# Mixture-of-experts tail of a perceiver block: the routing calculation in small pieces, list entries by rank, and the expert with most blocks numbered last

**Trace summary.** How to read it: one execution, slowest core, us unless ns; L and a number is a source line. 1 busy time by engine, 2 the same in 40 slices (tenths; PEclk the granted TensorE clock), 3 DMA queues, 4 the chain that set the end, 5 groups by cost and what they waited for, 6 DMA issues and landing times.

```text
span 893.4 us, 16409 instructions
## 1 busy us (share of the span) xinstructions
PE 832.3 (93%) x3984; PEld 603.9 (68%) x3985; DVE 437.1 (49%) x1158; ACT 353.2 (40%) x768; POOL 324.7 (36%) x434
## 2 busy tenths in 40 slices
PE   5999999999999986856999999999999999999982
PEld 4355655665555655645888778888888888888862
DVE  4454656665556657683333553462347333643351
ACT  2334344434434344111122344463357333643351
POOL 1000000000000000057770235766666666666632
PEclk9999999999999997978899999999999999999997
DMA  9887767777678741105112465788569865786652
GB/s 320 295 296 294 265 247 293 291 296 275 242 283 296 279 141 36 47 25 189 48 48 71 152 211 101 134 228 199 109 114 264 215 126 105 185 239 116 111 125 35
DMA packets 42665, 164.04 MB, mean 184 GB/s; under 512 B 8848, under 2 KB 9104, under 8 KB 35856
## 3 DMA queue, kind: packets, MB, share of 16 engines
q1 hardware_dynamic: 24240, 125.40, 38.8%
q0 software_dynamic: 18400, 38.35, 22.1%
HBM read 131.27 MB, written 32.46 MB: 183 GB/s over the span
## 4 chain that ended last, share of the span: by engine, by line
PE 86%; DVE 6%; DMA 3%; ACT 2%; issue 2%; POOL 1%; SPq 0%; DVEq 0%; ACTq 0%; POOLq 0%
PE psQ L1622 15%; PE psR L1622 15%; PE psO L1622 15%; PE psO L1488 6%; PE psS L1481 6%; PE psR L1474 5%; PE psA L1462 5%; PE psQ L1474 5%; PE psB L1636 2%; PE psB L1462 2%; PE psS L1534 2%; PE psO L1550 2%; PE psS L1519 2%; DMA xraw<-xT_dram 1%; DMA raw<-in_ew_dram 1%
## 5 line engine op out<-in xcount | busy, mean ns | idle before, releaser
L1622 PE MATMUL psQ<-wts,xh 128*128 (+1 forms) x424 | 140.6, 413 | 4.4 <-DVE wts L1108 2.6
L572 POOL TENSOR_TENSOR rstd<-veps,minus_half 128x1 f32<-128x1 f32 x48 | 26.4, 551 | 316.2 <-DVE veps L960 316.2
L1622 PE MATMUL psO<-wts,h_hi_T 128*128 (+1 forms) x420 | 131.1, 394 | 11.0 <-DVE h_lo_T L1094 8.4
L1622 PE MATMUL psR<-wts,xh 128*128 (+1 forms) x416 | 135.4, 407 | 0.7 <-issue 0.7
L634 POOL DMA_INDIRECT out_dram<-acc,idxs x73 | 117.4, 1608 | 36.2 <-POOL idxg L627 20.8
L1094 DVE TENSOR_TENSOR h_lo_T<-psB,h_hi_T 128x256 fp32r<-128x256 f32 x105 | 44.4, 423 | 132.3 <-ACT h_hi_T L824 132.3
L1622 PEld LDWEIGHTS psO<-wts,h_hi_T 128*128 128x128 f32 x420 | 79.1, 189 | 28.7 <-DVE h_lo_T L1094 7.4
L1622 PEld LDWEIGHTS psQ<-wts,xh 128*128 128x128 f32 x424 | 78.6, 195 | 20.1 <-issue 5.4
L1622 PEld LDWEIGHTS psR<-wts,xh 128*128 128x128 f32 x416 | 75.7, 191 | 16.7 <-issue 2.8
L1622 PE MATMUL psQ<-wts,xl 128*128 (+1 forms) x212 | 84.8, 400 | 0.0
L1622 PE MATMUL psO<-wts,h_lo_T 128*128 (+1 forms) x210 | 83.1, 396 | 0.0
(11 more groups left out here) (252 smaller groups left out, 1350.2 us busy)
## 6 DMA issues: line engine op xcount, KB each, us to landing
ctxT_sb<-in_ctxT_dram SPq DMA_DIRECT2D x16, 2048.0 KB, 8.1
ctx_sb<-in_ctx_dram SPq DMA_DIRECT2D x16, 2048.0 KB, 7.7
raw<-in_ew_dram SPq DMA_DIRECT2D x16, 1536.0 KB
acc<-in_x_dram SPq DMA_DIRECT2D x16, 256.0 KB, 8.1
mask_bias<-mask_dram SPq DMA_DIRECT2D x32, 128.0 KB, 2.9
xn_dram<-xn SPq DMA_DIRECT2D x16, 256.0 KB, 6.0
xT_dram<-xT SPq DMA_DIRECT2D x16, 256.0 KB, 2.3
xraw<-xT_dram SPq DMA_DIRECT2D x16, 256.0 KB, 2.6
```

What stands on the lines that cost most here:

```text
L1622: ins = pe.matmul(ps[:], a[:, c], w(c), start=first and k == 0, stop=last and k == 3 * chunks - 1)
```

**Old kernel.**

| | before |
|---|---|
| time, median of 3 | 895.13 us (893.61 to 897.14) |
| the profiled execution: its own time, its span | 895.02 us, 893.4 us |
| mean granted clock of TensorE | 0.974 |
| PE busy, DVE busy, ACT busy, POOL busy | 832.3, 437.1, 353.2, 324.7 us |
| PE busy in 365 to 425 us of the span | 15.29, 12.09 and 13.05 us in three stretches of 20 us |
| PE busy in 425 to 500 us | 20.00, 20.00 and 35.00 us in stretches of 20, 20 and 35 us |

**Task.**

```python
x = x + xattn(layernorm(x), ctx, ctx, mask)
x = x + attn(layernorm(x), Wq, bq, Wk, bk, Wv, bv)
x = x + ffn(layernorm(x), ...)

def ffn(x):                                # x: 2048 x 512
    scores = sigmoid(x @ router_weight.T)  # 16 experts in 4 groups
    sc = scores + e_bias
    ...                                    # best 2 groups, in them the best K = 4 experts: tidx
    tw = take_along_axis(scores, tidx, axis=1)
    tw = tw / (sum(tw, axis=1) + 1e-20) * 2.5
    routed = sum over the 4 experts e of a row:  tw * (silu(x @ gate_w[e].T) * (x @ up_w[e].T)) @ down_w[e].T
    shared = (silu(x @ sh_gate_w.T) * (x @ sh_up_w.T)) @ sh_down_w.T
    return routed + shared
```

**Change tried.** The finals are cut into small functions, and `dve_shared` gets four places for them in each tile instead of two; they go over tiles 1 to 9 instead of 1 to 3. Slots, addresses and entries are made rank by rank, and GpSimd writes the list by rank, each rank as soon as it is there (`F_RANK`). The tables are complete at step 104 in tile 9, and SP loads the first two experts behind tile 9 instead of tile 3. The expert with most blocks (of equal ones the first) is found, and the table `lower`, which says which expert stands ahead of which, is changed so that this expert's blocks come behind all others. The count of blocks comes from a sum of its own. The list is read back into the buffer from which it was initialised.

```diff
-        F_ADDR = 43
-        F_TABLE = F_ADDR + 42
+        F_RANK = (38, 46, 63, 78)
+        F_TABLE = 104
...
-        list_sb = sb("list_sb", [P, NB, 2], I32)
+        list_sb = list_init
...
             for t in range(YR):
                 sp_shared(t, t % 2, True, rows_freed)
+            for t in range(YR, NT - SPLIT_TILES - 2):
+                sp_shared(t, t % 2, True)
             sp.wait_ge(finals_step, F_TABLE)
             load_expert(0)
             load_expert(1)
-            with sp.Fori(2, NT // 2 - 1) as k:
+            with sp.Fori(NT // 2 - SPLIT_TILES // 2 - 1, NT // 2 - 1) as k:
                 for q in range(2):
                     sp_shared(2 * k + q, q, True)
...
-            pool.wait_ge(finals_step, F_ADDR)
-
-            for t in range(NT):
-                for r in range(K):
-                    pool.indirect_dma_start(out=list_dram, out_offset=bass.IndirectOffsetOnAxis(ap=addr[:, t, r:r + 1], axis=0),
+            for r in range(K):
+                pool.wait_ge(finals_step, F_RANK[r])
+                for t in range(NT):
+                    pool.indirect_dma_start(out=list_dram, out_offset=bass.IndirectOffsetOnAxis(ap=addr[:, r, t:t + 1], axis=0),
                                             in_=entry[:, t, r, :], in_offset=None).then_inc(listed, 16)
...
+            def largest():
+
+                step(dve.scalar_tensor_tensor(out=size_key[:], in0=nblk[:], scalar=float(E), in1=iota_b[:, 0:E], op0=ALU.mult, op1=ALU.subtract))
+                step(dve.tensor_reduce(out=size_max[:], in_=size_key[:], axis=AX.X, op=ALU.max))
+                step(dve.tensor_scalar(is_largest[:], size_key[:], size_max[:], None, ALU.is_ge))
+                step(dve.tensor_scalar(not_largest[:], size_key[:], size_max[:], None, ALU.is_lt))
+
+            def largest_last():
+
+                step(tt(lower[:], lower[:], is_largest[:].unsqueeze(2).to_broadcast([P, E, E]), ALU.max))
+                step(tt(lower[:], lower[:], not_largest[:].unsqueeze(1).to_broadcast([P, E, E]), ALU.mult))
+
+            def first_blocks():
+                step(dve.tensor_reduce(out=n_blocks[:], in_=nblk[:], axis=AX.X, op=ALU.add))
                 step(tt(nb_cmp[:], lower[:], nblk[:].unsqueeze(1).to_broadcast([P, E, E]), ALU.mult))
                 step(dve.tensor_reduce(out=first_blk[:], in_=nb_cmp[:], axis=AX.X, op=ALU.add))
...
             def dve_shared(t, q, more, pieces=None, part=None, routed=None):
                 h_mul(NSH * t, 0, silu_ready, h_ready, HT_done, False)
                 add_shared(t - 1, 1 - q)
+                if pieces and pieces[0]:
+                    pieces[0]()
                 h_lo(NSH * t, hh_ready, hl_ready)
                 if more:
                     x_lo(t + 1, 1 - q)
...
-                if pieces:
-                    pieces[0]()
+                if pieces and pieces[1]:
+                    pieces[1]()
                 h_mul(NSH * t + 1, 1, silu_ready, h_ready, HT_done, False)
+                if pieces and pieces[2]:
+                    pieces[2]()
...
                 h_lo(NSH * t + 1, hh_ready, hl_ready)
...
-                if pieces:
-                    pieces[1]()
+                if pieces and pieces[3]:
+                    pieces[3]()
...
-            dve_shared(1, 1, True, (finals_totals, blocks_positions))
-            dve_shared(2, 0, True, (slots_01, slots_23))
-            def experts_order():
-                finals_experts()
-                finals_order()
-            dve_shared(3, 1, True, (experts_order, finals_packed))
-            with dve.Fori(2, NT // 2 - SPLIT_TILES // 2) as k:
-                for q in range(2):
-                    dve_shared(2 * k + q, q, True)
...
+            dve_shared(1, 1, True, (None, totals_first, totals_middle, totals_last))
+            dve_shared(2, 0, True, (largest, largest_last, first_blocks, positions))
+            dve_shared(3, 1, True, (positions_done, places_0, addresses_0, weights_scaled))
+            dve_shared(4, 0, True, (entries_0, places_1, addresses_1, entries_present))
+            dve_shared(5, 1, True, (places_2, addresses_2, counts_compare, block_experts))
+            dve_shared(6, 0, True, (None, entries_2, block_changes, places_splits))
+            dve_shared(7, 1, True, (addresses_3, entries_3, order_compact, order_ids))
+            dve_shared(8, 0, True, (order_done, splits_done, packed_splits, packed_experts))
+            dve_shared(9, 1, True, (block_count, new_experts, new_packed, None))
+            for t in range(10, NT - SPLIT_TILES):
+                dve_shared(t, t % 2, True)
```

More of the change, by code:

```diff
@@ L212, in perceiver_block @@
         first_blk = sb("first_blk", [P, E])
+        size_key = sb("size_key", [P, E])
+        is_largest = sb("is_largest", [P, E])
+        not_largest = sb("not_largest", [P, E])
+        size_max = sb("size_max", [P, 1])
+        n_blocks = sb("n_blocks", [P, 1])
         end_blk = sb("end_blk", [P, E])
@@ L247, in perceiver_block @@
         slot_f = sb("slot_f", [P, K, NT])
[L248 to L251, removed]
+        slot_i = sb("slot_i", [P, K, NT], I32)
+        slot_b = sb("slot_b", [P, K, NT], I32)
+        slot_p = sb("slot_p", [P, K, NT], I32)
+        addr = sb("addr", [P, K, NT], I32)
         entry = sb("entry", [P, NT, K, 2], I32)
@@ L1239, in _, with totals_first @@
             total = psS2[:, 0:NT * E].rearrange("p (t e) -> p t e", t=NT)
-            def finals_totals():
+            def totals_first():
                 dve.wait_ge(route_consts, 12)
@@ L1245, in finals_totals, with totals_shift, totals_middle, totals_last @@
                 step(dve.tensor_copy(run[0][:], total))
[L1246 to L1252, removed]
+                totals_shift(0)
+            def totals_shift(n):
+                d, old, new = 1 << n, run[n % 2], run[1 - n % 2]
+                step(dve.tensor_copy(new[:, 0:d], old[:, 0:d]))
+                step(tt(new[:, d:NT], old[:, d:NT], old[:, 0:NT - d], ALU.add))
+            def totals_middle():
+                totals_shift(1)
+                totals_shift(2)
+            def totals_last():
+                totals_shift(3)
                 step(tt(nb_cmp[:], incl[:, NT - 1, :].unsqueeze(2).to_broadcast([P, E, E]), iota_m[:].unsqueeze(1).to_broadcast([P, E, E]), ALU.is_gt))
                 step(dve.tensor_reduce(out=nblk[:], in_=nb_cmp[:], axis=AX.X, op=ALU.add))
+            def largest():
[8 more added lines that the diff above has]
+                step(dve.tensor_reduce(out=n_blocks[:], in_=nblk[:], axis=AX.X, op=ALU.add))
                 step(tt(nb_cmp[:], lower[:], nblk[:].unsqueeze(1).to_broadcast([P, E, E]), ALU.mult))
                 step(dve.tensor_reduce(out=first_blk[:], in_=nb_cmp[:], axis=AX.X, op=ALU.add))
+            def positions():
                 step(tt(end_blk[:], first_blk[:], nblk[:], ALU.add))
-            def finals_positions():
                 step(tt(pos[:], prefix, incl[:], ALU.add))
@@ L1264, in finals_positions, with places, positions_done, places_0 @@
                                               in1=pos[:].rearrange("p t e -> p (t e)"), op0=ALU.mult, op1=ALU.add))
+            def places(r):
+                step(tt(pick[:], pick_all[:, :, r], pos[:], ALU.mult))
+                step(dve.tensor_reduce(out=slot_f[:, r], in_=pick[:], axis=AX.X, op=ALU.add))
+            def positions_done():
                 step(dve.tensor_scalar(first_blk[:], first_blk[:], float(P), None, ALU.mult))
                 step(tt(pos[:], pos[:], first_blk[:].unsqueeze(1).to_broadcast([P, NT, E]), ALU.add))
-            def finals_weights():
+            def places_0():
+                places(0)
+            def addresses(r):
+                step(dve.tensor_copy(slot_i[:, r], slot_f[:, r]))
+                step(dve.tensor_scalar(slot_b[:, r], slot_i[:, r], 7, None, ALU.logical_shift_right))
+                step(dve.tensor_scalar(slot_p[:, r], slot_i[:, r], P - 1, None, ALU.bitwise_and))
+                step(dve.scalar_tensor_tensor(out=addr[:, r], in0=slot_p[:, r], scalar=float(NB), in1=slot_b[:, r], op0=ALU.mult, op1=ALU.add))
+            def addresses_0():
+                addresses(0)
                 step(tt(tw_all[:], sig_all[:], sel_all[:], ALU.mult))
+            def weights_sum():
                 step(dve.tensor_reduce(out=tw_sum[:], in_=tw_all[:], axis=AX.X, op=ALU.add))
@@ L1273, in finals_weights, with entries, weights_scaled, entries_0 @@
                 step(dve.reciprocal(tw_inv[:], tw_sum[:]))
[L1274 to L1279, removed]
+            def entries(r):
                 step(tt(pick[:], pick_all[:, :, r], tw_all[:], ALU.mult))
                 step(dve.tensor_reduce(out=entry[:, :, r, 1].bitcast(F32), in_=pick[:], axis=AX.X, op=ALU.add))
[L1283 to L1292, removed]
+                assert count[0] == F_RANK[r], count
+            def weights_scaled():
+                weights_sum()
```

(55 more changed lines are left out.)

**Effect.** The kernel now needs 1.3% less time.

| | changed kernel | kernel before, beside it |
|---|---|---|
| time, median of 4 | 883.7 us (880.21 to 886.03) | 895.42 us (893.61 to 897.14) |
| ratio | 0.9866, 95% interval 0.9823 to 0.9909 | 1 |
| the profiled execution: its own time, its span | 885.5 us, 883.8 us | 895.02 us, 893.4 us |

The changed kernel is 11.7 us faster. The forecast was 878.7 us, a gain of 16.4 us; the time lies 0.3 us inside the upper end of its range.

The account below looks back on a forecast made before the run. In the shared experts' tiles PE should never wait, but VectorE holds it up. The kernel's 895.1 us less 16.4 us regained there gave 878.7 us, with nothing counted for the new order; range 872 to 884.

Parts of the forecast that it names:

- The gain in the shared experts' tiles: Shared tiles 1 to 5: nearly all new pieces fit VectorE's idle gaps, regaining 16.4 of 17.4 us lost to the finals.
- the prefix products: PE's products in tile 1: about 1 us of the 17.4 us lost stays for them.
- The stall for x behind the expert loads: Step from tile 5 to 6, 9.8 us too many: left in the sum, moved behind tile 9.
- The list: Its 64 writes start some 2 us later and end near 475 us, ahead of its read near 485.
- The largest expert last: Routed blocks: its weight-free stretch moves to the end; nothing counted, up to 3 us either way.
- the way to the other side: Other experts' loads and splits stand closer, PE waits for weights; must cost over 21 us, near 900 us; slower 0.04.

Follow-up runs that it names:

- the second set: The changed kernel once more, unaltered, run beside the other follow-up kernels against the kernel before: 882.71 us, ratio 0.9841.

**Why the prediction was right in sign and range, and too large in its gain.**

The forecast was 878.7 us, the measured time 883.7 us: a gain of 11.7 us where 16.4 were forecast. The main cause of the gain is the one that was named. The routing calculation, cut into small pieces and spread over nine tiles, no longer holds up TensorE.

**The gain in the shared experts' tiles: right, a little small.** The forecast was that 16.4 of the 17.4 us lost in tiles 1 to 5 come back, and that 1 us stays in tile 1 for the prefix products. From tile 1 to tile 5 the changed kernel takes 35.65 us instead of 52.26: 16.6 us gained, with a first step of 9.65 us, 0.94 more than an undisturbed tile (8.71). From tile 1's product to the last one of the shared experts the kernel before takes 155.06 us and the changed one 137.79: 17.3 us gained, 0.9 more than forecast. With the new order of the experts left out, the same stretch takes 137.78 us, so this gain belongs to the pieces. TensorE is busy in all of the 35.65 us; in the 52.26 us before it was busy 39.64, at a granted clock of 0.90 instead of 1.00. So 4.0 us of the gain are the clock, which the sum held without naming it.

**The stall for x behind the expert loads: right.** It was left in the sum because the order of the transfers around it is unchanged. VectorE was idle 8.62 us in it before and is idle 8.52 us in it now.

**The list: right in effect.** It was to end near 475 us, ahead of its read; its last write starts at 474.0 us and the read at 488.7. Only its first write came later than said, 5.4 us instead of some 2 behind the one of the kernel before (393.4 and 388.0).

**The largest expert last: the term that was mis-sized.** The prediction counted nothing, with up to 3 us either way. With the pieces and without the new order the kernel takes 880.3 us, with it 883.7 and 882.7 in two sets of runs, so it costs 2.4 to 3.4 us. In the second set, where both ran beside the same kernel before, the intervals of the two ratios overlap (0.9801 to 0.9881 and 0.9784 to 0.9855); that the cost is real rests on the stalls, which stand at the same blocks in every profiled execution with the order and in none without it, and on the order put alone into the kernel before. There it costs 4.7 us, with an interval of the ratio clear of 1 (1.0026 to 1.0067); 1.15 of them are its seven steps in the old lump. In the changed kernel the first 70 of the 73 routed blocks take 5.9 us more than in the kernel before (3.9 in a second execution); beside the kernel with the pieces alone the last three take 0.7 us less and the end behind the last product 1.6 us less. The larger part of the loss is the mechanism that the prediction named as the way to the other side, waits of TensorE for weights, at a smaller price. Worked out from the reference, the experts need 11, 3, 1, 14, 2, 0, 2, 1, 15, 3, 3, 13, 2, 1, 1 and 1 blocks. The last three are one block each. In the old order their hurry for weights falls into the last three blocks, where TensorE also stands for 2.5 us at the end of its loop. With the largest behind them it falls ahead of that expert's 15 blocks, and the 2.5 us of the tail are paid all the same. TensorE in the changed kernel, in the last of the one-block experts (psR, block 58 of the 73 routed blocks, counted from 1) and in the first block of the largest (psQ at 790.13, block 59) (start, duration, instruction, [idle before <-releaser]):

```profile
780.43 0.38 PE L1717 MATMUL psB<-ident,hbuf 128*128 128x128 f32 x2
782.67 0.72 PE L1703 MATMUL psR<-wts,xh 128*128 x2 [1.86 <-DVE wts L1504]
783.23 0.39 PE L1703 MATMUL psR<-wts,xl 128*128 x1
...
784.15 1.06 PE L1703 MATMUL psR<-wts,xh 128*128 x2
785.01 0.63 PE L1703 MATMUL psR<-wts,xl 128*128 x1
785.43 1.06 PE L1703 MATMUL psR<-wts,xh 128*128 x2
...
787.78 0.62 PE L1703 MATMUL psO<-wts,h_hi_T 128*128 x2
...
790.13 0.72 PE L1703 MATMUL psQ<-wts,xh 128*128 x2 [0.84 <-DVE wts L1504]
```

It waits 1.86 us for the split of the weights at 782.67 and again 0.84 us at 790.13. Between them the products take 1.06 us for a pair and 0.63 us for a single one instead of 0.62 and 0.39: the granted clock is 0.91 over the 20 us from 780 us, so TensorE ran at the lower of its two levels, 1.2 GHz, for a part of them, after a wait. The product of block 59 comes 13.94 us behind that of block 57 instead of 9.40. With the largest expert numbered first they take 9.39 us, and the kernel takes 879.2 us.

Three more blocks (39, 42 and 45), together 2.8 us longer, lie where the largest expert used to run. In the old order its 15 blocks run from about 681 to 753 us, and behind 696.2 us no weight load is issued in them; in the new one small experts follow each other there, and a gather of rows lands late (TensorE in the changed kernel):

```profile
717.60 0.65 PE L1543 MATMUL psA<-ident,xg 128*128 128x128 f32 x4 [1.31 <-DMA xg<-xn_dram,idxg]
```

In 700 to 725 us the transfers moved 169 GB/s and TensorE was busy 23.69 of 25 us. Without the new order the same stretch has 122 GB/s and a TensorE that is busy throughout. That the late gather comes from the weight loads beside it is argued from these numbers; no run took the loads away alone. With the largest expert numbered first the same small experts follow each other too, and the 70 blocks are only 0.8 us longer than before, so their sequence by itself does not explain the 2.8 us.

**The tail: a step that the prediction did not have.** It took the routed blocks as unchanged but for the order. In one profiled execution each, the kernel with the pieces and the old order takes 2.2 us more from block 70 to block 73 than the kernel before, and the kernel with the largest expert first, which has the same last blocks, 0.6 us more. VectorE goes there, ahead of block 71, through six loop iterations with nothing to do. An iteration takes 0.67 us in the kernel before and 0.85 us in the kernels with the pieces. In the kernel with the pieces and the old order TensorE waits 1.27 us for the product behind them, in the kernel before it does not. With the iterations taken out of both, block 71 follows block 70 after 6.53 and 6.54 us, where it was 8.20 and 9.36. So some 1.2 of the 2.2 us are these iterations. They are no loss everywhere: without them the kernel before takes the same time (ratio 0.9994, interval 0.998 to 1.0008), and the kernel with the pieces 878.2 us instead of 880.3, with overlapping intervals of the two ratios (0.978 to 0.982 and 0.9784 to 0.9855). The rest is block 72, which took 5.02 to 7.05 us in five executions with these last blocks. TensorE's granted clock falls behind the loop's end in four of the five, the kernel before among them; why block 72 differs so much stays open.

The sum of what the runs show: 17.3 us gained in the shared tiles, 0.6 to 2.2 lost in the tail, 2.4 to 3.4 lost by the order, together 11.7 to 14.3 us; measured were 11.7 and, in a second set of runs, 12.3 us. The range held the result by 0.3 us, the likeliest value was 5 us too low. That the tail stayed so small that the time still fell into the range is luck: no term of the forecast covered it.

**What to carry to other kernels.**

Work of another engine that stands on TensorE's path in lumps is paid in waits; cut to the size of the idle times that one undisturbed period shows (here 1.64 and 2.36 us in a tile of 8.71), it cost almost nothing here, and TensorE's clock stayed up as well. Before the order of unequal work is changed, look at what each short item hides behind: here several one-block experts in a row needed weights faster than they were ready, and that wait was cheapest in the last blocks. A loop with room for the worst case ends with empty iterations; before they are counted as a loss, look whether anything waits for what stands behind them. In the kernel before nothing did, and taking them out gained nothing.

**What the runs showed of the hardware.**

Equal register and branch instructions of VectorE's queue ran with different gaps in different builds: six empty iterations took 4.0 us in the kernel before and in the one with the order alone (868.0 to 872.0), and 5.0 to 5.1 us in all four executions of kernels with the pieces and the full loop. The loop is the same in source; why its gaps differ stays open. The Trainium skill, "Advanced Engine Details and Errata", section "Control Flow Timing", gives about 108 ns for a compare-and-branch. The trace does not agree: the records of it in VectorE's queue last 50 to 63 ns, and the measurement decides for the record. An iteration as a whole takes 0.67 to 0.85 us.

Unchanged code ahead of tile 1 ended between 359.79 and 363.44 us in eight executions. A difference of two single profiles below these 3.65 us is read from stretches, as here, and not from their spans.
